# The first quad's row maxima move from the causal attention into the end of the slot projections

## The edit

The masks (causal, causal transposed, identity) and the buffer of the maxima are now allocated outside of both stages; GpSimd makes the masks early in `slot_projections`. The 22 pieces of quad 0 run in `slot_projections`: one at the step of the last tile, two at the next step, and then three behind each of the last group's units, four behind the last. At step 16 the pieces come ahead of the transposes of the last tile. `causal_attention` begins with the split of these maxima and their transpose, and takes pieces only from quad 1 on. The rows of ones are made per stack, each with its own signal, instead of all three ahead of the first score; the value buffers are cleared one at a time.

```diff
+HALF = 512
+HT = HALF // P
+PIECES = [(t, range(h, h + n)) for t, n in ((7, 1), (6, 1), (5, 1), (4, 1), (3, 2), (2, 2), (1, 4), (0, 4)) for h in range(0, Q4, n)]
+def fill_piece(nc, ps, bank, qk, kk, masks, n):
...
+    for k, h in enumerate(heads):
+        for lo in range(0, w, HALF):
...
+            last = nc.tensor.matmul(ps[:, at, off:off + hi - lo], qk[0:NR, h, t * P:w], kk[0:NR, h, lo:hi], start=True, stop=hi < w)
+        last = nc.tensor.matmul(ps[:, at, off + t * P - lo:off + w - lo], masks[:, 2, :], masks[:, 0, :], start=False, stop=True)
+def take_piece(nc, ps, bank, nm, n):
...
+    return nc.vector.tensor_reduce(nm[:, heads[0]:heads[-1] + 1, t], src, AX.X, ALU.max, negate=True)
# in slot_projections
+        FIRST_PIECES = {(T - 1, None): range(0, 1), (T, None): range(1, 3)}
+        for i in range(NUN):
+            FIRST_PIECES[T + 1, i] = range(3 + 3 * i, 6 + 3 * i if i < NUN - 1 else len(PIECES))
# GpSimd, ahead of its loop
+            pool.drain()
+            for n, compare, fill, mul, step in ((0, ALU.is_ge, -1.0e30, 1, -1), (1, ALU.is_ge, -1.0e30, -1, 1), (2, ALU.not_equal, 1.0, 1, -1)):
+                pool.memset(masks[:, n, :], 0.0)
+                pool.drain()
+                pool.affine_select(out=masks[:, n, :], in_=masks[:, n, :], compare_op=compare, fill=fill, base=0, pattern=[[step, P]], channel_multiplier=mul)
+                pool.drain()
+            pool.engine_nop().then_inc(masked.sem, 1)
# TensorE
+            def pieces(s, i):
+                qs, ks = stacks(wide)
+                for n in FIRST_PIECES.get((s, i), ()):
+                    if n == 0:
+                        pe.wait_ge(masked.sem, 1)
+                        pe.wait_ge(hand.stacked[0].sem, 12 * 16)
+                    if n < R:
+                        pe.wait_ge(exped.sem, 3 * (T - R + n + 1))
+                    else:
+                        pe.wait_ge(taken.sem, n - R + 1)
+                    fill_piece(nc, ps, 2 * (n % R), qs[0], ks[0], masks, n).then_inc(pieced.sem, 1)
...
                 for g, i in units(s, 0):
                     unit(g, i)
-                if s <= T:
+                    if s > T:
+                        pieces(s, i)
+                if s < T:
                     turns(s)
                 for g, i in units(s, 1):
                     unit(g, i)
+                pieces(s, None)
+                if s == T:
+                    turns(s)
# VectorE
+            def maxima(s, i):
+                for n in FIRST_PIECES.get((s, i), ()):
+                    dve.wait_ge(pieced.sem, n + 1)
+                    take_piece(nc, ps, 2 * (n % R), row_maxima[:, 0], n).then_inc(taken.sem, 1)
...
                     for g, i in units(s, late):
                         evict(g, i)
+                        if s > T:
+                            maxima(s, i)
+                maxima(s, None)
# in causal_attention
-    ORDER += [(q - 1 - LEAD + piece_at[n] - dve_cost[n] / dve_cost.sum(), 2, "piece", q, n) for q in range(NQ) for n in range(len(PIECES))]
-    ORDER += [(q - LEAD + 0.09, 3, "turn_maxima", q, 0) for q in range(NQ)]
+    ORDER += [(q - 1 - LEAD + piece_at[n] - dve_cost[n] / dve_cost.sum(), 2, "piece", q, n) for q in range(1, NQ) for n in range(len(PIECES))]
+    ORDER += [(q - LEAD + (0.09 if q else -0.01), 3, "turn_maxima", q, 0) for q in range(NQ)]
# GpSimd: masks gone, ones and value buffers one at a time
+                if q < SLOTS:
+                    make_ones(q)
+                if q < NU:
+                    clear_values(q)
                 values(q)
# TensorE, first score of a quad
-                    if q == 0:
-                        pe.wait_ge(ones.sem, 1)
+                    if q < SLOTS:
+                        pe.wait_ge(ones.sem, q + 1)
# VectorE, ahead of everything else
+            divide(0)
```

More of the change, by code:

```diff
@@ L1632, in stack_quad, with slot_projections @@
             sp.dma_start(dst[r * DH:(r + 1) * DH, :, :], src[:, u, :, c, b, :]).then_inc(hand.stacked[q % SLOTS].sem, 16)
-def slot_projections(nc, sems, XE, ident, ps, scratch, v_all, spare, wide, spread, zeros, clear, hand):
+HALF = 512
+HT = HALF // P
+PIECES = [(t, range(h, h + n)) for t, n in ((7, 1), (6, 1), (5, 1), (4, 1), (3, 2), (2, 2), (1, 4), (0, 4)) for h in range(0, Q4, n)]
+def fill_piece(nc, ps, bank, qk, kk, masks, n):
+    t, heads = PIECES[n]
+    w = (t + 1) * P
+    per = max(1, HALF // w) if len(heads) == Q4 else 1
+    for k, h in enumerate(heads):
+        for lo in range(0, w, HALF):
+            hi = min(w, lo + HALF)
+            at = bank + (lo // HALF if len(heads) == 1 else k // per)
+            off = k % per * w
+            last = nc.tensor.matmul(ps[:, at, off:off + hi - lo], qk[0:NR, h, t * P:w], kk[0:NR, h, lo:hi], start=True, stop=hi < w)
+        last = nc.tensor.matmul(ps[:, at, off + t * P - lo:off + w - lo], masks[:, 2, :], masks[:, 0, :], start=False, stop=True)
+    return last
+def take_piece(nc, ps, bank, nm, n):
+    t, heads = PIECES[n]
+    w = (t + 1) * P
+    if len(heads) == 2:
+        src = ps[:, bank:bank + 2, 0:w]
+    else:
+        src = ps[:, bank:bank + 2, :].rearrange("p a n -> p (a n)")[:, 0:len(heads) * w].rearrange("p (h k) -> p h k", h=len(heads))
+    return nc.vector.tensor_reduce(nm[:, heads[0]:heads[-1] + 1, t], src, AX.X, ALU.max, negate=True)
+def slot_projections(nc, sems, XE, ident, ps, scratch, v_all, spare, wide, spread, zeros, clear, masks, row_maxima, hand):
     N = D
@@ L1665, in slot_projections @@
         scored, maxed, exped, probed = (sig(n) for n in ("scored", "maxed", "exped", "probed"))
+        masked, pieced, taken = sig("masked"), sig("pieced"), sig("taken")
         slotted, hi_out, evicted, mid_out, lo_out = (sig(n) for n in ("slotted", "hi_out", "evicted", "mid_out", "lo_out"))
@@ L1928, in _, with causal_attention @@
                         evict(g, i)
-def causal_attention(nc, sems, a, ident, ps, scratch, v_all, o_all, spare, wide, hand, tables_in):
+                        if s > T:
+                            maxima(s, i)
+                maxima(s, None)
+def causal_attention(nc, sems, a, ident, ps, scratch, v_all, o_all, spare, wide, masks, nm, hand, tables_in):
     NQ = B * DC * NU
@@ L1940, in causal_attention @@
     NRS = NR + NS
-    HALF = 512
-    HT = HALF // P
     LEAD = 0.3
@@ L1958, in causal_attention @@
     LAST = [max(m for m, (g, _) in enumerate(SCORES) if g == k) for k in range(NGR)]
-    PIECES = [(t, range(h, h + n)) for t, n in ((7, 1), (6, 1), (5, 1), (4, 1), (3, 2), (2, 2), (1, 4), (0, 4)) for h in range(0, Q4, n)]
     def diagonal(g):
@@ L1990, in causal_attention @@
         vq = [sb(f"t_vq{u}", [P, TB, Q4, 32]) for u in range(NU)]
[L1991 to L1994, removed]
+        causalT, identb = masks[:, 1, :], masks[:, 2, :]
         nmp = sb("t_nmp", [P, NS, Q4, TB], BF16)
@@ L2002, in sig @@
             return Signal(sems, "t_" + name)
-        masks, ones, v_ready = sig("masks"), sig("ones"), sig("v_ready")
+        ones, v_ready = sig("ones"), sig("v_ready")
         stacked = hand.stacked
@@ L2042, in _, with clear_values @@
         def _(pool):
[L2043 to L2054, removed]
+            def clear_values(u):
                 pool.memset(vq[u][:, :, :, :], 0.0)
@@ L2058, in _, with make_ones @@
                 pool.drain()
-            for v in range(SLOTS):
-                pool.memset(ks[v][NR:NRS, :, :], 1.0)
+            def make_ones(v):
+                pool.memset(ks[v][NR:NRS, :, :], 1.0).then_inc(ones.sem, 1)
                 pool.drain()
-            pool.engine_nop().then_inc(ones.sem, 1)
             def values(q):
@@ L2078, in _ @@
         def _(pe):
-            pe.wait_ge(masks.sem, 1)
             def enter(kind, q, n):
@@ L2087, in piece @@
             def piece(q, n):
-                t, heads = PIECES[n]
-                w = (t + 1) * P
                 if n == 0:
@@ L2093, in piece @@
                 bank = enter("piece", q, n)
[L2094 to L2103, removed]
+                fill_piece(nc, ps, bank, qs[q % SLOTS], ks[q % SLOTS], masks, n).then_inc(filled.sem, 1)
             def turn_maxima(q):
@@ L2107, in turn_maxima @@
                 pe.wait_ge(split.sem, q + 1)
-                nc.tensor.transpose(ps[0:NS * Q4 * TB, bank, :].bitcast(BF16)[:, 0:P], nmp[:, :, :, :].rearrange("p s h t -> p (s h t)"), identb[:, :]).then_inc(filled.sem, 1)
+                nc.tensor.transpose(ps[0:NS * Q4 * TB, bank, :].bitcast(BF16)[:, 0:P], nmp[:, :, :, :].rearrange("p s h t -> p (s h t)"), identb).then_inc(filled.sem, 1)
             def turn_o(q, half):
@@ L2132, in score @@
                     if diagonal(g):
-                        last = nc.tensor.matmul(ps[:, 4 + n % 2, k * w:k * w + P], identb[:, :], causalT[:, :], start=False, stop=True)
+                        last = nc.tensor.matmul(ps[:, 4 + n % 2, k * w:k * w + P], identb, causalT, start=False, stop=True)
                 last.then_inc(scored.sem, 1)
@@ L2191, in _, with divide @@
         def _(dve):
```

(19 more changed lines are left out.)

## The program it belongs to

```python
def pattention(x, K, V):
    scale = EMB ** (-0.5)
    a = jax.nn.softmax(scale * jnp.einsum('btc,nc->btn', x, K), axis=-1)
    return jnp.einsum('btn,nc->btc', a, V)

def causal_sdpa(q, k, v):
    T = q.shape[2]
    d = q.shape[-1]
    scores = jnp.einsum('bhqd,bhkd->bhqk', q, k) / jnp.sqrt(jnp.asarray(d, q.dtype))
    mask = jnp.tril(jnp.ones((T, T), dtype=bool))
    scores = jnp.where(mask, scores, jnp.asarray(-jnp.inf, q.dtype))
    attn = jax.nn.softmax(scores, axis=-1)
    return jnp.einsum('bhqk,bhkd->bhqd', attn, v)
...
h = layer_norm(x)
k = pattention(h, kK, kV)
q = pattention(h, qK, qV)
v = pattention(h, vK, vV)
```

## Baseline

| | |
|---|---|
| time, median of 3 (lowest to highest) | 1680.04 us (1676.47 to 1680.18) |
| profiled execution: time / span | 1682.39 us / 1681.0 us |
| mean granted TensorE clock | 0.944 |
| busy over the span: PE, DVE, ACT | 89%, 50%, 42% |
| last projection's copy on VectorE ends | 664.24 us |
| first mask instruction on GpSimd | 665.32 us |
| first piece's matmul of quad 0 | 667.80 us |
| maxima of quad 0 split | 693.25 us |
| first exponential of quad 0 | 702.11 us |

### Its profile

How to read it: one execution, slowest core, us unless ns; L and a number is a source line. 1 busy time by engine, 2 the same in 40 slices (tenths; PEclk the granted TensorE clock), 3 DMA queues, 4 the chain that set the end, 5 groups by cost and what they waited for, 6 DMA issues and landing times. The chain is left out here.

```text
span 1681.0 us, 28994 instructions
## 1 busy us (share of the span) xinstructions
PE 1496.0 (89%) x9966; PEld 1148.4 (68%) x9966; DVE 846.4 (50%) x2047; ACT 701.6 (42%) x1129; POOL 500.2 (30%) x517
## 2 busy tenths in 40 slices
PE   7789839999998698999999899997896799999992
PEld 4568729999997575344444266765675699999992
DVE  3768753444333674877777064545356443333232
ACT  2235413443342464266666622231574331444442
POOL 4487553122222123200000021112476242222222
PEclk9899969999999799699999999998999799999997
DMA  9691152222222979222341060000000322232324
GB/s 273 239 335 65 58 195 63 39 39 36 39 36 29 328 234 151 53 40 40 53 64 39 7 270 1 1 0 9 1 2 1 116 80 80 39 49 48 48 46 113
DMA packets 101605, 141.16 MB, mean 84 GB/s; under 512 B 11132, under 2 KB 89418, under 8 KB 99146
## 3 DMA queue, kind: packets, MB, share of 16 engines
q1 hardware_dynamic: 87162, 120.59, 25.4%
q0 software_dynamic: 14304, 18.75, 6.8%
HBM read 73.25 MB, written 66.06 MB: 83 GB/s over the span
## 5 line engine op out<-in xcount | busy, mean ns | idle before, releaser
L2654 PEld LDWEIGHTS ps<-m_rowsT,v_all 128*128 128x128 f32 x2496 | 291.7, 194 | 16.8 <-DVE m_rowsT L2770 10.2
L2654 PE MATMUL ps<-m_rowsT,v_all 128*128 128x128 f32 x2496 | 299.6, 279 | 3.6 <-DVE m_rowsT L2766 3.6
L2664 PE MATMUL ps<-experts_w,m_hid 128*128 (+1 forms) x1064 | 245.4, 379 | 2.1 <-DVE m_out L2803 1.3
L2589 POOL DMA_INDIRECT sums<-m_out,m_rows x78 | 121.1, 1552 | 412.6 <-DVE m_out L2803 220.2
L2171 ACT ACTIVATE experts_w<-ps 128x512 f32<-128x512 f32 (+1 forms) x304 | 166.9, 575 | 126.4 <-PE ps L2133 87.0
L2202 DVE TENSOR_REDUCE t_nm<-ps 128x1 f32<-128x1024 f32 (+7 forms) x176 | 177.5, 1029 | 69.9 <-PE ps L2102 68.3
L2664 PEld LDWEIGHTS ps<-experts_w,m_hid 128*128 128x128 f32 x1064 | 194.8, 190 | 25.4 <-issue 2.9
L2709 ACT ACTIVATE v_all<-experts_w 128x2048 f32 x78 | 148.3, 1903 | 23.2 <-DMA experts_w<-in_w_L 20.1
L2788 DVE TENSOR_TENSOR m_hid<-ps,m_gate 128x512 f32<-128x512 f32 x55 | 38.1, 692 | 191.4 <-ACT m_gate L2718 191.2
L2130 PE MATMUL ps<-experts_w 98*128 98x512 bf16 (+3 forms) x384 | 114.8, 332 | 6.0 <-ACT experts_w L2171 3.7
L2101 PE MATMUL ps<-experts_w 96*128 96x512 bf16 (+3 forms) x384 | 108.0, 361 | 11.9 <-DVE t_nm L2202 6.8
(11 more groups left out here) (409 smaller groups left out, 2643.8 us busy)
## 6 DMA issues: line engine op xcount, KB each, us to landing
queue_rows<-zeros SPq DMA_DIRECT2D x16, 2080.0 KB, 19.0
experts_w<-in_w_L SPq DMA_DIRECT2D x8, 2048.0 KB, 14.2
experts_w<-in_w_L SPq DMA_DIRECT2D x9, 1536.0 KB, 14.5
m_rows<-queue_rows SPq DMA_DIRECT2D x78, 130.0 KB, 2.1
experts_w<-q_parts SPq DMA_DIRECT2D x48, 128.0 KB, 4.7
experts_w<-k_parts SPq DMA_DIRECT2D x48, 128.0 KB, 7.5
v_all<-sums SPq DMA_DIRECT2D x8, 512.0 KB, 6.9
q_parts<-d_part_q SPq DMA_DIRECT2D x4, 768.0 KB, 7.8
```

Source lines behind the costliest of these rows:

```text
L2589: pool.indirect_dma_start(sums, bass.IndirectOffsetOnAxis(ap=rows[:, r % NB, :].bitcast(U32)[:, D:D + 1], axis=0), out[:, (lead + r) % 3, ...
L2654: last = nc.tensor.matmul(ps[:, 2 + 2 * m + c // 4, (c % 4) * P:(c % 4 + 1) * P], entering, row, start=(k == 0), stop=(k == DC - 1))
L2664: last = nc.tensor.matmul(ps[:, 1, 0:D], hid[:, n % 2, c * P:(c + 1) * P], leaving, start=(c == 0), stop=(c == FC - 1))
```

## A guess before measuring

With VectorE's pass moved into the tail, maxima come out near 687.3 instead of 695.7, so attention starts about 8 us sooner; as TensorE bounds the quads behind, the end moves by nearly that: 1672.5 us, range 1667 to 1681.

## On the chip

Run time stayed within half a per cent, down by 0.37%.

The changed kernel takes 1676.72 us (median of 20 runs, 1670.76 to 1681.46) against 1680.68 us (20 runs, 1676.03 to 1687.92) before. The ratio, estimated over all 20 runs of each, is 0.9963 with a 95% interval of 0.9953 to 0.9973, which is 4.5 to 7.9 us off 1680.68; the two medians by themselves are 3.96 us apart. The profiled executions have spans of 1676.2 and 1681.0 us.

A forecast was written before the change was run, and what follows sets the result against it.

The forecast's parts named there:

- The tail's steps of one unit and three pieces: In the slot projections' tail: 5.0 us a step early, 4.8 later, 4.1 for value units; last maximum taken near 685.
- Barrier, split and transpose: Between the pass's end and the transposed maxima: estimated at 2.3 us, bringing the maxima out near 687.3 instead of 695.7.
- From the transposed maxima to the first exponential: At the attention's start: the 6.4 us stay, filled by the second quad's first pieces, paced by VectorE.
- The start of the attention: Attention starts about 8 us sooner; the end moves by nearly that, as TensorE bounds the quads behind it.
- The way to slower: In the tail: waits on VectorE drop the clock to 1.2 GHz, adding some 14 us, giving 1686 us; slower 0.13.

The follow-up runs named there:

- the kernel with the cast freed: The changed kernel, with GpSimd starting its first memset of ones only after VectorE has split the maxima; 1673.88 us, ratio to the kernel before 0.9953.

## Looking back

### Why the prediction was right, and what it missed

The prediction was 1672.5 us with a range of 1667 to 1681, most likely faster by more than 0.3%. Measured were 1676.72 us and a ratio of 0.9963 (0.9953 to 0.9973). That the time fell inside the range says little, as the range also held the time before, 1680.68 us. The ratio is 0.37% faster, but its interval begins at 0.27%, and the medians are only 3.96 us (0.24%) apart where the forecast had some 7.5 us.

The main cause of the gain is that VectorE's pass over the first quad's scores, some 24 us of work for which everything else had to wait, no longer stands alone behind the projections. In the changed kernel its pieces ran between the projections' last units, and the pass ended 36.57 us after the last tile's normalisation, where it had ended after 45.01. Between the normalisation and the first exponential the kernel now needs 49.71 us instead of 54.42, and at the end of the attention 4.26 of those 4.71 us were left.

The runs divide this. With only the masks made early and the pass left in place, the pass ended 42.06 us after the normalisation, 2.95 us sooner than before. With the pass moved ahead of the barrier, but behind all units, it ended after 39.78 us, another 2.28 sooner. With its pieces between the units it ended after 36.57 us, another 3.21 sooner. These make 8.44 us. Behind the pass 1.52 us were lost up to the transposed maxima and 2.21 from there to the first exponential: 8.44 - 1.52 - 2.21 = 4.71 us. These are single executions each, and the one of the changed kernel lost 1.35 us to a fall of the clock within the tail, so overlap may be worth up to 4.56 us (39.78 less the 35.22 us after which the pass ended in an execution of the same tail whose clock held).

The steps one by one:

- The tail's steps of one unit and three pieces were put at 5.0 us early, 4.8 later and 4.1 for value units, 23.9 us from the first unit to the sixth. The mechanism was right; that the sum fits is in part luck. The five steps took 4.98, 6.08, 4.61, 4.42 and 4.03 us, 24.12 in all, the 6.08 with the unit at the low clock; in the execution whose clock held they took 22.77 us, so the estimate was 1.1 us too long. The pass was to end near 685 us instead of 692.70, or 7.7 us sooner; counted from the normalisation it ended 8.44 us sooner.
- Barrier, split and transpose were to take 2.3 us behind the pass, 0.7 less than the 2.98 of before. Wrong: they took 4.50 us (686.14 to 690.64), as the estimate held no wait for GpSimd. The change makes the ones at the very start of the attention's stage, where the cast now stands too, and the memset of 3.51 us held the cast for all its length. With GpSimd told to wait for the split, the cast took 0.18 us again and the whole step 1.18 us, so without the hold the estimate would have been too long. The Trainium skill, "SBUF — State Buffer", section "Who interferes with whom", says that a cast can enter a mode that needs a pair of SBUF ports shared with GpSimd, and that whoever comes first blocks the other for the whole instruction; the trace agrees, 3.51 us beside 3.51 us, the memset 0.04 us ahead. The same section of the Trainium skill also says that reductions never take that pair on this chip, and the traces agree: VectorE's reductions, which here read from PSUM, kept their 1.18 us beside the same memset in the kernel with the masks alone.
- From the transposed maxima to the first exponential 6.4 us were to stay. Wrong in size: 8.64 us, 2.21 more. Seven pieces of the second quad now stand behind the transpose and ahead of the first score in TensorE's order, at VectorE's pace; before, two of the seven stood ahead of the transpose. With three instead of seven there, the first exponential came 3.41 us sooner.
- The start of the attention was to carry through to its end, as TensorE bounds it. Held for the changed kernel, with 4.26 of 4.71 us, and for the kernel with the cast freed (4.16 of 4.67 us). With the masks alone 1.94 of 2.95 us were left; where the rest went is not shown. It did not hold for the kernel with three pieces ahead of the first score: 3.41 us at the first exponential, none at the end. There the same work was only put in another order, and TensorE, busy for 257.2 of the 268.3 us from the transposed maxima to the end, still had to do it; that this is the reason is argued and not shown by itself.
- The way to slower was the clock falling to 1.2 GHz inside the tail. It did fall, for one unit of six, which took 3.28 us instead of 1.93. In the kernel with the cast freed, whose tail is the same, it did not fall at all. So the price was 1.35 us in one execution and not the 14 us of a tail at the low clock throughout.

So the attention was to start 8.4 us sooner and started 4.71 us sooner. The pass gained 0.7 us more than forecast, and the two terms behind it were each 2.2 us too small: both followed the kernel before, though the change had altered what stands next to them. The time came out 4.2 us above the forecast by the medians, and about 2 us by the ratio.

### What to carry to other kernels

When a stage's first work is moved ahead, see what its other engines do at the moment where the shortened chain now begins: work that had 20 us of shadow (here the memset of ones) may land on the chain. Read a shift from a mark ahead of the change to one well behind it, within each trace; the marks moved by 4.71 and 4.26 us while the stretches ahead of them and behind them differed by 1.88 and 2.42 us from one execution to the other. And read it at the end of the stage too: here reordering alone moved the first exponential by 3.41 us and the end by nothing.

### What was not expected of the hardware

A VectorE instruction that is held by GpSimd shows as busy, not as idle: the profile gives the cast 3.51 us of busy time with 0.32 us of idle time ahead, and nothing names GpSimd as its releaser. It is found only by an instruction of the same shape elsewhere (0.18 us) and by looking at what ran beside it. The memset itself took 3.51 us for just 2 partitions of 4,096 numbers, more than three times the 0.96 us of one over 128 partitions of 1,024: between these two its length goes with the numbers per partition and not with how many partitions there are.

In the tail, the granted clock fell to the lower level for one unit in two executions with this interleaving (0.50 and 0.51 from 662 to 664 us; 3.28 and 3.63 us for the unit) and not in a third (1.00, 1.93 us), whose instructions in this stretch are the same.
